# A spiking layer's input copied in step order, its decay mask on ScalarE, a constant first guess, integer router compare, and six warmers left out

## The chip, the cores and the metric

One Trainium2 chip, all 8 cores. Each core works on its own batch row with the same program; the cores exchange nothing. The time is the device time of the slowest core in microseconds. Before the change it is 207.75 us, the median of 3 runs (207.37 to 208.19).

## The reference

Per core x has 512 tokens of 128 channels, and four residual blocks follow each other: a linear attention with a depthwise convolution, a mixture of experts, a spiking block, and the same mixture of experts again. The parts that matter here:

```python
def lif_step(v, x_t):
    v = v + (x_t - v) * TAU_INV          # TAU_INV = 0.5
    s = spike(v - V_TH)                  # V_TH = 1.0
    v = v * (1.0 - s)
    return (v, s)
...
x1 = layernorm(residual + attn_out, ln1_g, ln1_b)
h1 = jnp.einsum('btd,fd->btf', x1, W1) + b1      # F = 512
s1 = lif_scan(h1)                                # 512 steps, one after another
h2 = jnp.einsum('btf,df->btd', s1, W2) + b2
ffn_out = lif_scan(h2)
return layernorm(x1 + ffn_out, ln2_g, ln2_b)
...
scores = xt @ Wg
ew, ei = jax.lax.top_k(scores, K)                # K = 2 of E = 8
ew = jax.nn.softmax(ew, axis=-1)
for e in range(E):
    h = jax.nn.silu(xt @ W1[e]) * (xt @ W3[e])
    out = out + combine[:, e:e + 1] * (h @ W2[e])
```

A LIF layer is a scan over time: with u_t the potential before the reset, u_t = keep_(t-1) * u_(t-1) + x_t / 2, where keep is 0.5 if u < 1 and 0 if not. A spike is u >= 1.

## The kernel before

The 512 tokens are cut into halves A and B of 256. Work is in units: A1 and B1 are the first mixture of experts on either half, A2 and B2 the second. Between them lies the spiking block: the layer `rkv` (3 channel groups) in front, then `ffn` (4 groups of 128 channels, the reference's `h1`), then `out` (1 group, `h2`). Every engine has its program written out by hand in order, and semaphores join them; nothing is scheduled by a tool.

A LIF layer is computed in three parts. First, a half is cut into 16 segments of `LONG` = 16 steps, which are run side by side (`segments`, L1139 to L1149): step i of all segments and 4 groups is one instruction of 4 x 16 values. Each segment starts `WARM_F` = 26 steps early from zero, so a half takes 42 steps, 26 of them warm steps that go to `warm_u` and 16 that go to `f_u` (the trace calls its memory `experts_f`, and `f_u` is a view of it). A step is an update, u = seg_v * 0.5 + x (L1139, a copy for the first), and, but for the last, a reset, seg_v = (u < 1) * u (L1149). Each is a yield of a generator, and each waits for the one before it. The input lies in `f_in` in order of time, so the 16 values of one step are 16 values apart.

Second, the spikes (`ffn_spikes`, L1239) go to TensorE for the next product, which `ffn_out` does. Third, `ffn_check` proves them: `rescan` makes `f_keep` from the potentials (L1169), scans the whole half in time order with it (L1175), and compares the result with the spikes (L1244). For `out` the check `out_check` is all there is: a first pass with the mask of the input itself (`d_keep<-d_in`) as a guess, a second with the mask of the first pass, and a comparison (L1206). TensorE counts the mismatches (`count_wrong`, L454), ScalarE reads the count (L703), and where it is not zero, GpSimd does the half again, step by step (`prove_behind`, `run`); where it is zero, it only signals `proved`. `g_tokens` on TensorE (L550) waits for that and starts the last norm, from which the input of A2 or B2 is made.

VectorE fills its waiting time with steps of the other half's chain: `meanwhile(n)` does n yields of every generator in `running`. During `ffn_check(A)`, `out_check(A)`, the norms of A and unit A2, that is `ffn_b`; in A2 what is left of it is finished by `ffn_b_end` after the product (3, 1) of expert 3.

ScalarE's `ffn_fill` (L742) halves `h1`, adds the bias and writes it from PSUM to `f_in`, one instruction for each of 4 groups; the chain of a half waits for all four. In a unit, ScalarE's `silu` of expert e waits for TensorE's `up`, VectorE multiplies (`hidden`, L1083), TensorE's `down` (L392) follows for the expert before. In A2 ScalarE weighs the outputs (L672) and TensorE adds them up (L404); in A1 and B2 VectorE does both (L1098). The weights come from `route` (L1051 to L1076): the best two scores and their numbers, a cast of the numbers to floats (`best_nof`, L1061), a compare with 0 to 7, a product with the top weights, which ScalarE makes meanwhile. `keep_warm(n)` (L304) issues n matmuls of zeros that nobody reads.

## Time and profile before

| | us |
|---|---|
| median of 3 runs (lowest, highest) | 207.75 (207.37, 208.19) |
| profiled execution, its time | 207.05 |
| profiled execution, span of its slowest core (6) | 205.2 |
| spans of the 8 cores | 203.0 to 205.2 |
| VectorE busy in the span | 153.4 |
| TensorE busy in the span | 158.1 |
| ScalarE busy in the span | 60.6 |
| GpSimd busy in the span | 31.5 |

Unit A1 runs from 29 to 53 us, B1 to 77, the spiking block from there to 147 (its last steps of half B lie inside A2), A2 from 147 to 179, B2 to the end. A group's row gives its busy time, then the mean of one instruction in ns, then its engine's idle time just before it and who ended it. A row of a timeline gives the start, the length, the engine and line, and in brackets the idle time before it and who ended it; lengths of neighbours overlap a little.

### The profile page before, as it was taken

To read this page: it belongs to the slowest core of one execution; us is meant where nothing else is said; L and a number is where in the kernel's file an instruction comes from. 1 tells how busy PE (TensorE), PEld (TensorE's weight loads), DVE (VectorE), ACT (ScalarE), POOL (GpSimd) and SP (SyncE) were. 2 spreads that over 40 slices of the span, in tenths; PEclk is the share of its full clock that TensorE was granted. 3 is DMA by queue.
4 is the path that set the end of the run, shared out by engine and by line. 5 is a ranking of instruction groups with operands and counts; after the bars stand their busy time and mean duration, and the time that the engine had idled before them with its cause. 6 is when DMAs were issued, how large, how long until landed. Compare 5 with 4: busy or idle time off the path is not lost.

```text
span 205.2 us, 3181 instructions; the slowest of 8 cores (203.0 to 205.2 us)
## 1 busy us (share of the span) xinstructions
PE 158.1 (77%) x1004; PEld 124.2 (61%) x1010; DVE 153.4 (75%) x629; ACT 60.6 (30%) x168; POOL 31.5 (15%) x64
## 2 busy tenths in 40 slices
PE   7679969999999997755003973559678979889992
PEld 2359449999999983433001642215478959578991
DVE  2273465866769998988999989997898994547662
ACT  4174103422364541314000060000324344243320
POOL 3236966000200003040000110002200000200000
PEclk9997696999999999999655698588999999999999
DMA  5897000000000000000000000000000000000000
GB/s 99 220 358 256 6 0 0 2 3 0 2 3 0 2 3 0 0 3 0 0 0 0 2 0 3 0 0 0 0 2 3 2 0 5 0 26 0 5 0 26
DMA packets 2818, 5.27 MB, mean 26 GB/s; under 512 B 368, under 2 KB 1648, under 8 KB 2672
## 3 DMA queue, kind: packets, MB, share of 16 engines
q1 hardware_dynamic: 2800, 5.06, 8.3%
q8 instruction: 8, 0.13, 0.3%
q14 instruction: 10, 0.08, 0.1%
HBM read 4.80 MB, written 0.26 MB: 25 GB/s over the span
## 4 chain that ended last, share of the span: by engine, by line
DVE 44%; PE 43%; issue 6%; ACT 2%; POOL 2%; DMA 1%; DVEq 0%; ACTq 0%
PE down_bank L392 11%; DVE seg_v L1149 10%; DVE warm_u L1139 6%; PE down_bank L304 4%; DVE experts_f L1139 3%; PE up_a L292 3%; PE up_b L292 3%; PE up_b L294 3%; PE up_b L293 3%; PE up_a L293 3%; PE up_a L294 3%; PE side L404 2%; DVE hidden L1083 2%; DVE rkv_u L1139 2%; DVE experts_f L1175 2%
## 5 line engine op out<-in xcount | busy, mean ns | idle before, releaser
L304 PE MATMUL down_bank<-warmer 128*128 128x512 bf16 x114 | 35.4, 450 | 3.2 <-ACT wrong_sink L703 1.4
L392 PE MATMUL down_bank<-down_w,hidden 128*128 128x128 f32 x256 | 34.4, 277 | 3.1 <-DVE acc L1098 1.4
L392 PEld LDWEIGHTS down_bank<-down_w,hidden 128*128 128x128 f32 x256 | 31.3, 191 | 4.4 <-issue 3.9
L304 PEld LDWEIGHTS down_bank<-warmer 128*128 128x128 bf16 x119 | 12.9, 113 | 17.6 <-issue 9.3
L1149 DVE SCALAR_TENSOR_TENSOR seg_v<-warm_u 128x64 f32<-128x64 f32 (+2 forms) x106 | 21.4, 214 | 1.2
L454 PE MATMUL side<-mismatch,ones_b 128*1 128x256 bf16 x16 | 3.4, 331 | 22.1 <-DVE mismatch L1206 17.7
L643 ACT ACTIVATE silu<-up_a 128x256 f32<-128x256 f32 x32 | 12.3, 383 | 27.1 <-PE up_a L294 22.5
L292 PE MATMUL up_a<-x_hi,experts_lo 128*128 128x256 f32 x56 | 19.1, 340 | 0.9 <-DVE hidden L1083 0.8
L1083 DVE TENSOR_TENSOR hidden<-silu,up_a 128x256 f32<-128x256 f32 x32 | 13.4, 417 | 7.3 <-ACT silu L643 7.3
L292 PE MATMUL up_b<-x_hi,experts_lo 128*128 128x256 f32 x64 | 18.5, 289 | 0.2 <-DVE hidden L1083 0.2
L293 PE MATMUL up_b<-x_hi,experts_hi 128*128 128x256 f32 x64 | 18.3, 286 | 0.0
L294 PE MATMUL up_b<-x_lo,experts_hi 128*128 128x256 f32 x64 | 18.3, 286 | 0.0
L1083 DVE TENSOR_TENSOR hidden<-silu,up_b 128x256 f32<-128x256 f32 x32 | 13.4, 419 | 4.6 <-ACT silu L643 3.7
L454 PEld LDWEIGHTS side<-mismatch,ones_b 128*1 128x1 bf16 x16 | 1.1, 90 | 25.1 <-DVE mismatch L1206 19.5
L293 PE MATMUL up_a<-x_hi,experts_hi 128*128 128x256 f32 x56 | 16.0, 285 | 0.0
L294 PE MATMUL up_a<-x_lo,experts_hi 128*128 128x256 f32 x56 | 15.9, 285 | 0.0
L643 ACT ACTIVATE silu<-up_b 128x256 f32<-128x256 f32 x32 | 12.3, 384 | 9.7 <-PE up_b L294 9.6
L1139 DVE SCALAR_TENSOR_TENSOR warm_u<-seg_v,f_in 128x64 f32<-128x64 f32 x50 | 13.1, 262 | 0.7
L672 ACT ACTIVATE weighted<-down_bank,comb 128x128 f32<-128x128 f32 x30 | 9.4, 364 | 14.0 <-PE down_bank L392 12.1
L292 PEld LDWEIGHTS up_b<-x_hi,experts_lo 128*128 128x128 f32 x64 | 12.5, 196 | 0.4 <-DVE hidden L1083 0.4
L293 PEld LDWEIGHTS up_b<-x_hi,experts_hi 128*128 128x128 f32 x64 | 12.5, 196 | 0.0
L294 PEld LDWEIGHTS up_b<-x_lo,experts_hi 128*128 128x128 f32 x64 | 12.5, 195 | 0.0
(213 smaller groups left out, 309.2 us busy)
## 6 DMA issues: line engine op xcount, KB each, us to landing
experts_f<-in_experts SPq DMA_DIRECT2D x4, 512.0 KB, 10.1
down_w<-in_down SPq DMA_DIRECT2D x1, 1024.0 KB, 12.5
x_tok<-in_x SPq DMA_DIRECT2D x1, 256.0 KB, 2.9
attn_w<-in_attn_w SPq DMA_DIRECT2D x1, 256.0 KB, 4.9
rkvo_w<-in_rkvo SPq DMA_DIRECT2D x1, 256.0 KB, 10.7
lif_w<-in_lif_w SPq DMA_DIRECT2D x1, 256.0 KB, 11.2
lif_f<-in_lif_w SPq DMA_DIRECT2D x1, 256.0 KB, 12.4
out_x<-moe_out SPq DMA_DIRECT2D x2, 128.0 KB, 1.9
```

Source lines behind the costliest of these rows:

```text
L292: mm(out, w_lo, m_hi, start=True, stop=False)
L293: mm(out, w_hi, m_hi, start=False, stop=False)
L294: return mm(out, w_hi, m_lo, start=False, stop=True)
L304: mm(bank[:], warmer[:, 0:P], warmer[:], start=True, stop=True)
L392: last = mm(down_bank[:, at * C:(at + 1) * C], hidden[:, e % 2, c, j * P:(j + 1) * P], down_w[:, e, c], start=(c == 0), stop=(c == CHUNKS ...
L404: mm(where, ident, flat(weighted[:, e % 2]), start=False, stop=(e == weighed_aside(u) - 1))\
L454: ins = mm(side2[0:1, 0:HN], ones_b[:], mismatch[:, c], start=(c == 0), stop=(last and c == columns[-1]))
L643: activation(silu[:, c, span(u.half)], up_banks[c][0][:, 0:HN], ACT.Silu).then_inc(s.silu_done, 1)
L672: last = activation(weighted[:, e % 2, at], down_bank[:, at * C:(at + 1) * C], ACT.Copy, scale=comb[:, j, e:e + 1])
L1083: v.tensor_tensor(hidden[:, e % 2, c, span(u.half)], silu[:, c, span(u.half)], up_banks[c][1][:, 0:HN], ALU.mult).then_inc(s.gated, 1)
L1139: done[n] = chain.did(v.scalar_tensor_tensor(u_i, seg_v[h][:, c:d, 0:count], HALF, x_i, ALU.mult, ALU.add))
L1149: done[n] = chain.did(v.scalar_tensor_tensor(seg_v[h][:, c:d, 0:count], u_i, V_TH, u_i, ALU.is_lt, ALU.mult))
```

## The change

1. `ffn_fill` writes the input of the `ffn` layer twice: first to a new tile `f_steps` [128, 4, 16, 34], in which the 16 values of one step of a half lie side by side (row: step within its segment; the 34 columns: 2 of zeros, 16 of A, 16 of B), then to `f_in`, now without its warm columns. The chains read `f_steps` and wait for the first four fills; the scans of the check read `f_in` and wait for all eight.
2. `f_keep` is made by ScalarE from the spikes, 0.5 - 0.5 * spike, in one instruction of 4 x 256 values (`ffn_keep`), in place of four on VectorE from the potentials. VectorE does two steps of B's chain in half A, then waits for `kept`. In ScalarE's order it stands behind `ffn_fill(B)` for half A, and behind the first `silu` of expert 4 in A2 for half B.
3. The first pass of `out_check` uses a constant 0.5 (`all_half`, a new memset on GpSimd) as its mask.
4. The cast in `route` goes; the compare reads the integers.
5. `keep_warm(6)` between A2 and B2 goes.

Core of the diff:

```diff
-        f_in = sb("f_in", [P, FCH, WARM_F + N])
+        f_in = sb("f_in", [P, FCH, N])
+
+        F_LEAD = -(-WARM_F // LONG)
+        f_steps = sb("f_steps", [P, FCH, LONG, F_LEAD + N // LONG])
...
             add(A2, E - 2)
             add(A2, E - 1)
-            keep_warm(6)
             features(B2)
...
+                first, last = F_LEAD + h * (HN // LONG), F_LEAD + (h + 1) * (HN // LONG)
+
                 for k in range(FCH):
                     act.wait_ge(to.lif1_ps, k + 1)
-                    activation(f_in[:, k, WARM_F + h * HN:WARM_F + (h + 1) * HN], wide_banks[k][:, 0:HN], ACT.Identity,
+                    activation(f_steps[:, k, :, first:last].rearrange("p r s -> p s r"),
+                               wide_banks[k][:, 0:HN].rearrange("p (s r) -> p s r", r=LONG), ACT.Identity,
                                scale=HALF, bias=half_b1[:, k:k + 1]).then_inc(to.f_filled, 1)
+                for k in range(FCH):
+                    activation(f_in[:, k, span(h)], wide_banks[k][:, 0:HN], ACT.Identity,
+                               scale=HALF, bias=half_b1[:, k:k + 1]).then_inc(to.f_filled, 1)
+
+            def ffn_keep(h):
+
+                act.wait_ge(of_half[h].spiked, 1)
+                activation(f_keep[:, :, h * HN + 1:(h + 1) * HN + 1], f_spike[:, :, span(h)], ACT.Copy,
+                           scale=-HALF, bias=HALF).then_inc(of_half[h].kept, 1)
...
             ffn_fill(B)
+            ffn_keep(A)
             out_fill(A)
...
-            mixture(A2, {4: lambda: out_fill(B), 5: lambda: count_behind(B)})
+            mixture(A2, {(4, 0): lambda: ffn_keep(B), 4: lambda: out_fill(B), 5: lambda: count_behind(B)})
...
+            g.memset(all_half[:], HALF)
...
                 st.did(ins)
-                st.settle()
-                st.did(v.tensor_copy(part(best_nof, u.half), part(best_no, u.half)[:, :, 0:TOP]))
+                meanwhile()
                 st.settle()
                 shape = [P, HT, E]
-                meanwhile()
                 for k in range(TOP):
                     ins = v.tensor_tensor(part(pick[:, k], u.half), expert_no.unsqueeze(1).to_broadcast(shape),
-                                          part(best_nof, u.half)[:, :, k:k + 1].to_broadcast(shape), ALU.is_equal)
+                                          part(best_no, u.half)[:, :, k:k + 1].to_broadcast(shape), ALU.is_equal)
...
-                        x_i = layer.x[:, c:d, first:first + reach:seg]
+                        if layer is ffn:
+
+                            row, at = (i - warm) % LONG, F_LEAD + h * count + (i - warm) // LONG
+                            x_i = f_steps[:, c:d, row, at:at + count]
+                        else:
+                            x_i = layer.x[:, c:d, first:first + reach:seg]
...
             def ffn_check(h, between=nothing):
-                rescan(ffn, h, between=between)
+                between()
+                if h == B:
+
+                    dve.wait_ge(of_half[A].proved, ffn.check + 1)
+                meanwhile(2)
+                dve.wait_ge(of_half[h].kept, 1)
+                dve.wait_ge(of_half[h].f_filled, 2 * FCH)
+                for c in range(FCH):
+                    ins = st.did(scan(ffn, h, c))
+                    meanwhile()
+                st.settle(ins)
...
             def out_check(h):
...
-                rescan(out, h, d_in)
+                if h == B:
+
+                    dve.wait_ge(of_half[A].proved, BEHIND + 1)
+                ins = st.did(v.tensor_tensor_scan(d_u[:, 0, span(h)], all_half[:], d_in[:, 0, span(h)],
+                                                  d_u[:, 0, HN - 1:HN] if h else 0.0, ALU.mult, ALU.add))
+                meanwhile()
+                st.settle(ins)
                 rescan(out, h)
```

What it moves, as each engine's list of instructions in order shows it. VectorE (DVE) behind the end of half A's chain, from `ffn_spikes(A)` on. Before:

```order
L1239 TENSOR_SCALAR f_spike<-experts_f 128x4x256
L1169 TENSOR_SCALAR f_keep<-experts_f 128x256 x4
L1175 SCALAR_TENSOR_TENSOR experts_f<-f_keep,f_in 128x256
L1149 SCALAR_TENSOR_TENSOR seg_v<-warm_u 128x4x16
L1175 SCALAR_TENSOR_TENSOR experts_f<-f_keep,f_in 128x256
```

Now:

```order
L1257 TENSOR_SCALAR f_spike<-experts_f 128x4x256
L1168 SCALAR_TENSOR_TENSOR seg_v<-warm_u 128x4x16
L1158 SCALAR_TENSOR_TENSOR warm_u<-seg_v,f_steps 128x4x16
L1194 SCALAR_TENSOR_TENSOR experts_f<-f_keep,f_in 128x256
L1168 SCALAR_TENSOR_TENSOR seg_v<-warm_u 128x4x16
L1194 SCALAR_TENSOR_TENSOR experts_f<-f_keep,f_in 128x256
```

The four `f_keep` are gone, and a reset and an update of half B's chain stand where they were, ahead of the first scan.

ScalarE (ACT) from the second half's `x1T` to the fill of the `out` layer. Before:

```order
L738 ACTIVATE x1T<-side,consts 128x256
L742 ACTIVATE f_in<-up_a,half_b 128x256 x2
L742 ACTIVATE f_in<-up_b,half_b 128x256 x2
L746 ACTIVATE d_in<-side,half_b 128x256
```

Now:

```order
L740 ACTIVATE x1T<-side,consts 128x256
L746 ACTIVATE f_steps<-up_a,half_b 128x16x16 x2
L746 ACTIVATE f_steps<-up_b,half_b 128x16x16 x2
L750 ACTIVATE f_in<-up_a,half_b 128x256 x2
L750 ACTIVATE f_in<-up_b,half_b 128x256 x2
L756 ACTIVATE f_keep<-f_spike 128x4x256
L760 ACTIVATE d_in<-side,half_b 128x256
```

There are eight fills for four (128x16x16 is the scattered form), and `f_keep` of half A stands between them and `d_in`.

VectorE in A2, around the end of half B's chain; `hidden<-silu,up_a` is the product of c = 0, up_b that of c = 1, of experts 3 and 4. Before:

```order
L1083 TENSOR_TENSOR hidden<-silu,up_a 128x256
L1149 SCALAR_TENSOR_TENSOR seg_v<-experts_f 128x4x16
L1139 SCALAR_TENSOR_TENSOR experts_f<-seg_v,f_in 128x4x16
L1149 SCALAR_TENSOR_TENSOR seg_v<-experts_f 128x4x16
L1083 TENSOR_TENSOR hidden<-silu,up_b 128x256
L1139 SCALAR_TENSOR_TENSOR experts_f<-seg_v,f_in 128x4x16
L1239 TENSOR_SCALAR f_spike<-experts_f 128x4x256
L1169 TENSOR_SCALAR f_keep<-experts_f 128x256 x4
L1175 SCALAR_TENSOR_TENSOR experts_f<-f_keep,experts_f,f_in 128x256 x4
L1244 SCALAR_TENSOR_TENSOR mismatch<-experts_f,f_spike 128x1024
L1083 TENSOR_TENSOR hidden<-silu,up_a 128x256
L1083 TENSOR_TENSOR hidden<-silu,up_b 128x256
L1169 TENSOR_SCALAR d_keep<-d_in 128x256
L1175 SCALAR_TENSOR_TENSOR d_u<-d_keep,d_u,d_in 128x256
```

Now:

```order
L1097 TENSOR_TENSOR hidden<-silu,up_a 128x256
L1158 SCALAR_TENSOR_TENSOR experts_f<-seg_v,f_steps 128x4x16
L1168 SCALAR_TENSOR_TENSOR seg_v<-experts_f 128x4x16
L1158 SCALAR_TENSOR_TENSOR experts_f<-seg_v,f_steps 128x4x16
L1097 TENSOR_TENSOR hidden<-silu,up_b 128x256
L1257 TENSOR_SCALAR f_spike<-experts_f 128x4x256
L1194 SCALAR_TENSOR_TENSOR experts_f<-f_keep,experts_f,f_in 128x256 x4
L1272 SCALAR_TENSOR_TENSOR mismatch<-experts_f,f_spike 128x1024
L1097 TENSOR_TENSOR hidden<-silu,up_a 128x256
L1097 TENSOR_TENSOR hidden<-silu,up_b 128x256
L1282 SCALAR_TENSOR_TENSOR d_u<-all_half,d_u,d_in 128x256
L1188 TENSOR_SCALAR d_keep<-d_u 128x256
```

Half B's chain ends one step earlier, ahead of the product (3, 1), and between spikes and scans VectorE has no instruction left; the mask of the input is gone from the second layer.

## Rows read from the trace of the kernel before

**Rows 1.** The page: busy time and share of each engine, and granted TensorE clock, 40 slices.

```profile
PE 158.1 (77%) x1004; PEld 124.2 (61%) x1010; DVE 153.4 (75%) x629; ACT 60.6 (30%) x168; POOL 31.5 (15%) x64
...
PEclk9997696999999999999655698588999999999999
```

**Rows 2.** Groups of instructions, shapes apart: busy us, mean ns | idle before them.

```profile
L1149 DVE SCALAR_TENSOR_TENSOR seg_v<-warm_u 128x64 f32<-128x64 f32 x70 | 15.4, 220 | 0.7
...
L1139 DVE SCALAR_TENSOR_TENSOR warm_u<-seg_v,f_in 128x64 f32<-128x64 f32 x50 | 13.1, 262 | 0.7
...
L1139 DVE SCALAR_TENSOR_TENSOR experts_f<-seg_v,f_in 128x64 f32<-128x64 f32 x32 | 8.7, 271 | 0.8
L1149 DVE SCALAR_TENSOR_TENSOR seg_v<-experts_f 128x64 f32<-128x64 f32 x30 | 8.0, 268 | 0.8
...
L608 ACT ACTIVATE experts_hi<-experts_f 128x1024 fp32r<-128x1024 f32 x4 | 4.0, 1048 | 2.3 <-DMA experts_f<-in_experts 2.3
```

**Rows 3.** VectorE's timeline: start us, length us, engine, line, operation, operands.

```profile
96.20 0.21 DVE L1143 COPY warm_u<-f_in 128x64 f32<-128x64 f32 x1
...
116.14 0.49 DVE L959 BATCH_NORM_STATS2 ln_a_stats<-side 128x6 f32<-128x128 f32 x2
...
123.41 0.21 DVE L1143 COPY warm_u<-f_in 128x64 f32<-128x64 f32 x1
```

**Rows 4.** ScalarE's timeline, the fills of both halves.

```profile
95.10 0.90 ACT L742 ACTIVATE f_in<-up_b,half_b 128x256 f32<-128x256 f32 x2
...
121.41 0.90 ACT L742 ACTIVATE f_in<-up_a,half_b 128x256 f32<-128x256 f32 x2 [0.79 <-PE up_a L511]
122.28 0.91 ACT L742 ACTIVATE f_in<-up_b,half_b 128x256 f32<-128x256 f32 x2
```

**Rows 5.** VectorE's timeline, from half A's spikes to the norm.

```profile
124.87 0.69 DVE L1239 TENSOR_SCALAR f_spike<-experts_f 128x1024 bf16<-128x1024 f32 x1
...
126.28 0.68 DVE L1175 TENSOR_TENSOR_SCAN experts_f<-f_keep,f_in 128x256 f32<-128x256 bf16 x1
...
132.74 0.29 DVE L1169 TENSOR_SCALAR d_keep<-d_in 128x256 bf16<-128x256 f32 x1
...
133.12 0.68 DVE L1175 TENSOR_TENSOR_SCAN d_u<-d_keep,d_in 128x256 f32<-128x256 bf16 x1
...
139.99 0.50 DVE L959 BATCH_NORM_STATS2 ln_g_stats<-side 128x6 f32<-128x128 f32 x2 [1.14 <-PE side L551]
```

**Rows 6.** VectorE's timeline in the routers of A1 and B1, and TensorE's in B2.

```profile
36.61 0.17 DVE L1061 CAST best_nof<-best_no 128x4 f32<-128x4 uint32 x1
36.81 0.26 DVE L1066 TENSOR_TENSOR pick<-consts,best_nof 128x16 f32<-128x16 f32 x2
...
58.30 0.26 DVE L1072 TENSOR_TENSOR pick<-pick,top_w 128x16 f32<-128x16 f32 x2 [0.32 <-ACT top_w L660]
...
187.64 0.80 PE L392 MATMUL down_bank<-down_w,hidden 128*128 128x128 f32 x5 [0.42 <-DVE acc L1098]
```

**Rows 7.** VectorE's timeline at the end of half B's chain, and ScalarE's `silu` there.

```profile
159.78 0.27 DVE L1139 SCALAR_TENSOR_TENSOR experts_f<-seg_v,f_in 128x64 f32<-128x64 f32 x1
...
161.50 2.67 DVE L1175 TENSOR_TENSOR_SCAN experts_f<-f_keep,experts_f,f_in 128x256 f32<-128x256 bf16 x4
...
160.65 0.38 ACT L643 ACTIVATE silu<-up_a 128x256 f32<-128x256 f32 x1 [0.16 <-PE up_a L294]
```

**Rows 8.** TensorE's timeline between A2 and B2, and VectorE's operand for it.

```profile
178.02 0.70 PE L404 MATMUL side<-weighted,consts 128*128 128x256 f32 x2 [0.28 <-ACT weighted L672]
178.78 1.24 PE L304 MATMUL down_bank<-warmer 128*128 128x512 bf16 x5
179.85 0.38 PE L298 MATMUL side<-consts,resn 128*128 128x128 f32 x2
...
177.74 0.60 DVE L971 TENSOR_SCALAR resn<-res,ln_res_mv,ln_res_rstd 128x128 f32<-128x128 f32 x2 [1.14 <-POOL ln_res_rstd L800]
```

**Rows 9.** GpSimd's timeline, one small instruction.

```profile
144.71 0.21 POOL L805 TENSOR_TENSOR ln_res_shift<-ln_res_shift,ln_res_rstd 128x2 f32<-128x2 f32 x1
```

More of the change, by code:

```diff
@@ L8 @@
 Unit = namedtuple("Unit", "no moe half")
-Layer = namedtuple("Layer", "check x u keep spike warm")
+Layer = namedtuple("Layer", "check x lead u keep spike warm")
 class Steps:
@@ L788, in _ @@
             g.memset(rkv_in[:, :, 0:WARM_RKV], 0.0)
-            st.did(g.memset(f_in[:, :, 0:WARM_F], 0.0))
+            st.did(g.memset(f_steps[:, :, :, 0:F_LEAD], 0.0))
             st.settle()
@@ L863, in run @@
                 with pool.Fori(0, HN) as t:
-                    g.tensor_tensor(u_now, kept, layer.x[:, :, bass.ds(t + (layer.warm + start), 1)], ALU.add)
+                    g.tensor_tensor(u_now, kept, layer.x[:, :, bass.ds(t + (layer.lead + start), 1)], ALU.add)
                     pool.drain()
@@ L1183, in rescan @@
                     meanwhile()
-                between()
                 if h == B:
```

16 lines of the change are left out of this document (8 added, 8 removed).

## Prediction

> **What bounds the kernel now.** I read the page first, then the groups by shape, then VectorE's timeline against ScalarE's and TensorE's. On the page [rows 1] no engine is full (TensorE 77%, VectorE 75%), so the limit changes by stage, and the row of granted clocks shows where: it falls to 5 and 6 tenths in slices 20 to 23, about 97 to 118 us, where TensorE has nothing to do while VectorE runs the segment chains. That stage, from the end of unit B1 (77 us) to unit A2 (147 us), is VectorE's; A2 (147 to 179 us) alternates between VectorE and TensorE; A1, B1 and B2 are TensorE's, apart from one wait each.
>
> A segment step is one of two small instructions [rows 2]. With every operand in runs of 16 values (`seg_v<-warm_u`) it takes 220 ns. With one operand read at a stride of 16 values (`warm_u<-seg_v,f_in`) it takes 262 ns, with input and output at that stride 271 ns, with both reads strided 268 ns. So stride costs 42 to 51 ns per step and only once, whichever operands have it. This is the price on which half of the change rests.
>
> **Warm steps of half A.** Of the 41 update steps of a half (the first is a copy), 25 are warm: they write `warm_u`, which is already in runs, and after the change they read `f_steps` in runs too. 25 x (262 - 220) = **-1.05 us**. All of them lie between the copy at 96.20 us [rows 3] and the statistics of x1 at 116.14 us, on an engine that does not stop, so they count in full.
>
> **The other 16 steps** write `experts_f` at a stride of 16 as before; only their read becomes dense. No row has a strided output alone. Bounds: 0 (271 stays) and -51 ns (220). The strided output added only 9 ns to an instruction that had a strided read, which speaks for it being the cheaper of the two, but it could as well be hidden behind the read; I take -20 ns, in between. Two such steps lie ahead of 116.14: **-0.04**.
>
> **The fills** now go to `f_steps` with each value 136 bytes from the last, and four dense fills follow for `f_in`. Four old fills take 0.47 us each and end at 96.00 and 123.19 us [rows 4]; the chains start at 96.20 and 123.41 [rows 3]. ScalarE writing at a stride is in no row. Bounds by the nearest rows: nothing, or VectorE's 42 ns per 64 values, which is 0.16 us per fill of 256. I take 0.04 per fill, from the 9 ns that a strided output added (9 x 4 = 36 ns). Half A: 0.16 in all, covered by the 0.20 between 96.00 and 96.20: **0**. Half B: from the statistics at 116.14 to the last fill are 7.05 us of small steps over POOL, ScalarE and TensorE that get no shorter; with 0.16 and the wait the copy comes 7.24 after instead of 7.27: **-0.03**. VectorE's own work before it shrinks by 12 x 0.02, so here VectorE begins to wait for ScalarE, and what the later steps save before the copy is lost. The four dense fills run behind: ScalarE is free 1.72 us (four starts 0.43 apart [rows 4]) after the last `f_steps` fill, while the spikes come some 2 us after it, so `ffn_keep` is not held; the margin is 0.3. Then two more steps of A and two warm ones of B: **-0.12**.
>
> **f_keep, half A.** Today the spikes start at 124.87, four instructions make `f_keep`, and the scans start at 126.28 [rows 5]: 1.41 us. Now: 0.69 for the spikes, then ScalarE over 128x1024 from immediates, for which the copy of experts of that size is the row (1048 ns [rows 2]), and two handovers of 0.05: 1.84, **+0.43**. VectorE puts two steps of B's chain into the gap and then stands.
>
> **First pass of the second layer.** `d_keep<-d_in` and the step behind it go: 132.74 to 133.12 [rows 5], **-0.38**. Between scans and the last comparison eight warm steps remain, 8 x 42 ns: **-0.34**. VectorE then waits 1.14 us at 139.99 for TensorE, a chain (count, read, branch, product) that starts from the comparison; it moves along with it. TensorE's nine warmers before `count_out(A)` still end ahead of it. From 139.99 to `x_lo` at 146.8 the time is set by POOL, ScalarE and TensorE: no change, and steps that become shorter only leave VectorE idle.
>
> **Router cast.** The cast at 36.61 and the compare at 36.81 are 0.20 apart [rows 6]. The compare reads the integers instead; the cast read the same ones at the same cost as its neighbours. In A1 and B2 TensorE stands before `down(1)` for the first weighted sum (0.42 of idle before 187.64 in B2 [rows 6]), and the top weights are there in time: **-0.40** for the two. In B1 nothing: the pick at 58.30 waits 0.32 for `top_w` anyway. In A2 it is on VectorE's path up to the weights: **-0.20**, and eight strided-output steps ahead of them **-0.16**.
>
> **A2, half B's check.** Here the move of `f_keep` loses. By the count of steps the chain now ends one step earlier (the last step at 159.78 [rows 7] was alone in its slot), but ScalarE takes `ffn_keep(B)` only behind `silu` of expert 4, at 160.65, which waits for TensorE, full by then. 160.65 + 0.38 + 1.05 and two handovers give scans at 162.13 instead of 161.50: **+0.63**, and there is no chain left to fill it. The constant first pass gives 0.40 back (0.38 in half A, with a step behind it): **+0.23** together.
>
> **Warmers before B2.** They start at 178.78 and B2's transposes at 179.85 [rows 8]. Their operand is written by 178.34, and the last add of A2 ends at 178.72, so they can start at 178.75: **-1.10**. The pause on TensorE that then remains is the one for `x_hi`, some 0.6 us; warmers covered none of it before.
>
> The longer memset on POOL (`all_half`) falls between 2.3 and 5.0 us, where POOL idles.
>
> **Sum:** -1.05 - 0.04 - 0.03 - 0.12 + 0.43 - 0.38 - 0.34 - 0.40 - 0.36 + 0.23 - 1.10 = **-3.16 us**. Against the profiled execution (207.05 us, span 205.2) that is 203.9; the median of the three runs is 0.7 higher, so 207.75 - 3.16 = **204.6 us**. With the dearest bounds of steps and fills the sum is -2.0, with the cheapest -3.6.
>
> **Rivals.**
>
> 1. *A strided write costs as much as a strided read.* Then the 16 steps save nothing (+0.24), and each fill takes 0.16 more: half A's chain starts 0.44 later, half B's 0.48 later than in my sum. -3.16 + 1.16 = -2.0, **205.75 us**. For it: 262, 268 and 271 ns are nearly one number, as if any stride set the rate. Against it: 9 ns for the output. The Trainium skill, page SBUF — State Buffer, section Specifications (TRN2), says that SBUF works in 16-byte lines and that moving to a new line each time costs; it makes no exception for writes or for ScalarE, so it speaks for this rival and against the change's new fill, whose every value lands in another line.
>
> 2. *The clock falls once the six warmers are gone.* In the slices of B2 TensorE is busy at nine tenths of the clock or more [rows 1]. If the pause took it to the lower level for 2 us of that work, it would cost 2 us more at half rate: **206.6 us**. Against it: the pause is 0.6 us behind a stretch that is full, and it was there before.
>
> 3. *The other side, by the guess.* If a constant 0.5 were a worse first guess than `d_in`, one wrong spike in one core would send POOL through its loop of 256 steps with at least four instructions each, at 0.2 us at least (the shortest in [rows 9]): over **400 us**. It decides from one mismatch. Against it: with the reference's own numbers half of the second layer's input never passes 0.70 and its potential never reaches 1 in any row, so both guesses are exact.
>
> 4. *The other side, by the fill.* Above about 1.0 us per scattered fill, 0.56 more than now, both chains wait 4 x 0.56 each, less the margin of 0.2 and the 0.2 that the sum holds: about +4.2, so +1.0 in all, **208.8 us**. It needs more than three times the price of a strided read. Between rival 1 and this one lies the case of no change.
>
> **Chances.** My sum 0.62; rival 1 0.22; rival 2 0.06; rival 3 0.01; rival 4 0.02; a loss between rivals 1 and 4, 0.07. About 0.5% (1 us) is what a measurement of this kernel tells from no change. The forecast, rival 1 and half of rival 2 are faster by more: 0.88; half of rival 2 and the case in between are no change: 0.09; 0.03 is slower. The range goes from the cheapest bounds, with some spread of a median of three, 203.7, to beyond rival 1, 206.3.
>
> **What would show it.** `warm_u<-seg_v,f_steps` at 220 ns, and `experts_f<-seg_v,f_steps` between 220 and 271; the latter with the fills of `f_steps` (0.47 or up to 0.63) decides rival 1. The first copy from `f_steps` should start without idle before it, the second with a short wait for ScalarE. Scans 1.84 us behind the start of A's spikes, and a gap of over 0.6 us on VectorE between B's spikes and scans, with ScalarE's `silu` ahead of `f_keep`. Transposes of B2 within 0.1 us of the last add, at a granted clock of 1.00. I am wrong if the gap behind B's spikes does not open, if the warm steps stay near 262, or if a redo loop runs.

## The result and the profile after

The changed kernel takes 205.06 us (median of 4 runs) beside 207.81 us for the one before on the same chip: a ratio of 0.987, 95% interval 0.983 to 0.992. It is faster by 1.3%, or 2.75 us where 3.16 were forecast, and the time lies in the predicted range. The mean span over all eight cores and all executions is 204.1 us before (204.0 to 204.3 on the four chips that the experiments used) and 201.3 us after; it is used below as a steadier measure than the slowest core, though between executions of one kernel it too varies by some 0.5 us. Executions in which a whole die is slowed are left out of the ratios and mean spans, while the medians of the change and of kernels 1, 2, 7, 8, 9 and 11 hold one or two of them (without these kernel 11 is at 202.7 us, and the others move by 0.1 us at most).

The page of the slowest core (core 2), answering to [rows 1]:

```profile
PE 157.2 (77%) x1004; PEld 123.2 (61%) x1004; DVE 149.0 (73%) x615; ACT 66.6 (33%) x178; POOL 31.7 (16%) x65
...
PEclk9787599999999999996855599876999999999999
```

The groups by shape of the same core (busy us, mean ns of one, idle before), answering to [rows 2]:

```profile
L1168 DVE SCALAR_TENSOR_TENSOR seg_v<-warm_u 128x64 f32<-128x64 f32 x70 | 15.4, 221 | 0.7
L1158 DVE SCALAR_TENSOR_TENSOR warm_u<-seg_v,f_steps 128x64 f32<-128x64 f32 x50 | 11.0, 219 | 0.7
L1158 DVE SCALAR_TENSOR_TENSOR experts_f<-seg_v,f_steps 128x64 f32<-128x64 f32 x32 | 8.5, 265 | 0.8
...
L746 ACT ACTIVATE f_steps<-up_a,half_b 128x256 f32<-128x256 f32 x4 | 2.7, 730 | 2.1 <-PE up_a L514 2.0
L756 ACT ACTIVATE f_keep<-f_spike 128x1024 bf16<-128x1024 bf16 x2 | 2.1, 1054 | 0.8 <-DVE f_spike L1257 0.8
L750 ACT ACTIVATE f_in<-up_a,half_b 128x256 f32<-128x256 f32 x4 | 1.6, 468 | 0.0
```

VectorE lost 4.4 us of work and ScalarE took on 6.0. The warm steps fell from 262 to 219 ns. The steps that still write at a stride fell only from 271 to 265: a strided output costs nearly what a strided read costs. A fill that scatters its 256 values takes 0.73 us (0.69 to 0.74 by core) where the dense one behind it, like that of [rows 4], takes 0.47.

The rest is read stage by stage. Each row below is the distance between two starts on VectorE's timeline, the same in all eight cores within 0.05 us unless a second number is given.

| from .. to | before, us | after, us | forecast | measured |
|---|---|---|---|---|
| x_lo of A1 .. its comb | 6.02 (7.1 on three cores) | 5.87 (6.9 on two, 6.1 on one) | -0.20 | -0.15 |
| x1 statistics of A .. its first copy | 7.03 (8.4, 8.3 on two cores) | 7.29 (8.4, 8.8 on two) | 0 | +0.26 |
| that copy .. x1 statistics of B | 19.92 | 18.90 | -1.09 | -1.02 |
| x1 statistics of B .. its first copy | 7.26 | 7.42 (8.6 on one) | -0.03 | +0.16 |
| that copy .. spikes of A | 1.46 | 1.33 | -0.12 | -0.13 |
| spikes of A .. last comparison | 10.46 | 10.18 | -0.29 | -0.28 |
| last comparison .. norm statistics | 4.66 to 4.76 | 3.45 to 5.13 | 0 | -1.2 to +0.5 |
| norm statistics .. x_lo of A2 | 6.79 | 6.76 | 0 | -0.03 |
| x_lo of A2 .. spikes of B | 13.27 | 12.42 | -0.36 | -0.85 |
| spikes of B .. x_lo of B2 | 20.60 | 20.00 (21.6 on one) | -0.87 | -0.60 |
| x_lo of B2 .. its comb | 5.92 | 5.77 | -0.20 | -0.15 |

Core 6, ScalarE's and VectorE's timelines at the end of half B (start us, length us), with the chain's end and the late mask; they answer to [rows 7]:

```profile
156.11 0.69 DVE L1257 TENSOR_SCALAR f_spike<-experts_f 128x1024 bf16<-128x1024 f32 x1
158.43 2.68 DVE L1194 TENSOR_TENSOR_SCAN experts_f<-f_keep,experts_f,f_in 128x256 f32<-128x256 bf16 x4 [1.64 <-issue]
...
157.01 0.38 ACT L645 ACTIVATE silu<-up_a 128x256 f32<-128x256 f32 x1 [0.16 <-PE up_a L297]
157.29 1.05 ACT L756 ACTIVATE f_keep<-f_spike 128x1024 bf16<-128x1024 bf16 x1
```

The scans start 2.32 us behind the spikes (1.41 before): ScalarE has `silu` of expert 4 in front of the mask, as foreseen, and VectorE stands 1.64 us. The last step that stood alone in its slot is gone, so the spikes come 0.30 earlier, but `silu` does not: the gap opened by that much more.

The row from `x_lo` of A2 to the spikes of B fell by 0.85 us, which is more than the lengths of the steps explain. Where the step's length hardly changed, the instruction behind it may still start earlier. Here is a step that writes `experts_f` at a stride and the product of the unit behind it, first with the strided read (kernel 4 below, core 3), then with the dense one (the change, core 3):

```profile
156.45 0.28 DVE L1145 SCALAR_TENSOR_TENSOR experts_f<-seg_v,f_in 128x64 f32<-128x64 f32 x1
156.64 0.41 DVE L1089 TENSOR_TENSOR hidden<-silu,up_b 128x256 f32<-128x256 f32 x1
...
154.98 0.27 DVE L1158 SCALAR_TENSOR_TENSOR experts_f<-seg_v,f_steps 128x64 f32<-128x64 f32 x1
155.12 0.41 DVE L1097 TENSOR_TENSOR hidden<-silu,up_b 128x256 f32<-128x256 f32 x1
```

Over all cores the product starts 0.19 us behind the step's start with the strided read and 0.14 behind it with the dense one. The step's own reset, which needs its result, starts 0.30 behind it either way. Five such places lie in this row, and kernel 4 shows it 0.21 longer. With 0.34 for the cast (kernel 8) and 0.30 for the step that ended early, that is the whole 0.85.

**The clock decides a good part of which core is slowest.** The larger bracketed numbers of the table are stretches in which TensorE had the half clock. They are not all: `x_lo` of A1 comes at 28.4 us on one core and at 30.9 on another, and of the 2.2 us by which core 2 is above the mean span, 1.4 lie ahead of that point and 1.2 ahead of A's first copy. Here TensorE's second pair of products of half A, `up_b`, on core 6 and on core 2, and the copy that waits for it on core 2:

```profile
92.72 1.03 PE L514 MATMUL up_b<-x1T,lif_w 128*128 128x256 f32 x4
...
94.82 1.91 PE L514 MATMUL up_b<-x1T,lif_w 128*128 128x256 f32 x4
...
97.53 0.19 DVE L1162 COPY warm_u<-f_steps 128x64 f32<-128x64 f32 x1 [1.67 <-ACT f_steps L746]
```

And in A2, TensorE on core 5: it stands 1.73 us for the comparison that comes late because of the mask, and 1.4 us after the count has begun its products grow from 0.28 to 0.41. Below it the granted clock in windows of 2 us (window, length, PE busy, clock), for core 5 and then for core 6, whose clock held:

```profile
162.70 0.60 PE L457 MATMUL side<-mismatch,ones_b 128*1 128x256 bf16 x4 [1.73 <-DVE mismatch L1272]
...
163.81 0.28 PE L296 MATMUL up_a<-x_hi,experts_hi 128*128 128x256 f32 x1
...
164.30 0.41 PE L296 MATMUL up_b<-x_hi,experts_hi 128*128 128x256 f32 x1
```

```profile
162.00:164.00 2.00, 1.30 (x10) 1.00 0.00 0
164.00:166.00 2.00, 2.00 (x12) 0.50 0.00 0
...
162.00:164.00 2.00, 1.57 (x12) 1.00 0.00 0
164.00:166.00 2.00, 2.00 (x17) 1.00 0.00 0
```

Core 5 loses 1.59 us there. Before the change that wait was 1.16 us on all cores and none lost its clock in this place.

The row "last comparison .. norm statistics" is the clock too. Its last part is TensorE's three warmers and four products ahead of the statistics, at half clock on all eight cores before (core 3 below) and at full clock on cores 3, 4 and 5 after (core 5 below). These are the cores with the shortest times in this row, 3.45 to 3.92 us.

```profile
137.22 1.46 PE L304 MATMUL down_bank<-warmer 128*128 128x512 bf16 x3 [1.38 <-ACT wrong_sink L703]
...
135.75 0.82 PE L307 MATMUL down_bank<-warmer 128*128 128x512 bf16 x3 [1.38 <-ACT wrong_sink L705]
```

### The profile page after: what moved, and what is told of

Read it like the earlier page. It is cut to its first block, busy times and chain, and to the rows that moved or that the text cites. A ratio compares the mean times of both kernels' runs of the same rounds, so it can differ in the third digit from the quotient of the medians.

```text
span 203.3 us, 3172 instructions; the slowest of 8 cores (199.0 to 203.3 us)
## 1 busy us (share of the span) xinstructions
PE 157.2 (77%) x1004; PEld 123.2 (61%) x1004; DVE 149.0 (73%) x615; ACT 66.6 (33%) x178; POOL 31.7 (16%) x65
## 4 chain that ended last, share of the span: by engine, by line
PE 47%; DVE 33%; ACT 6%; issue 6%; POOL 4%; DMA 2%; DVEq 0%; ACTq 0%
PE down_bank L395 13%; DVE seg_v L1168 6%; DVE warm_u L1158 3%; PE down_bank L307 3%; PE up_b L295 3%; PE up_a L295 3%; PE up_b L297 3%; PE up_b L296 3%; PE side L407 3%; PE up_a L296 2%; PE up_a L297 2%; PE side L301 2%; DVE experts_f L1194 2%; DVE rkv_u L1158 2%; DMA x_tok<-in_x 2%
## 5 line engine op out<-in xcount | busy, mean ns | idle before, releaser
L307 PE MATMUL down_bank<-warmer 128*128 128x512 bf16 x113 | 34.8, 453 | 2.7 <-ACT wrong_sink L705 1.4
L307 PEld LDWEIGHTS down_bank<-warmer 128*128 128x128 bf16 x113 | 12.4, 114 | 17.2 <-issue 9.6
L645 ACT ACTIVATE silu<-up_a 128x256 f32<-128x256 f32 x32 | 12.3, 383 | 27.5 <-PE up_a L297 22.9
L295 PEld LDWEIGHTS up_b<-x_hi,experts_lo 128*128 128x128 f32 x64 | 12.0, 188 | 0.3 <-DVE hidden L1097 0.3
L296 PEld LDWEIGHTS up_b<-x_hi,experts_hi 128*128 128x128 f32 x64 | 12.0, 188 | 0.0
L295 PEld LDWEIGHTS up_a<-x_hi,experts_lo 128*128 128x128 f32 x56 | 10.6, 189 | 2.2 <-DVE hidden L1097 1.5
```

Source lines behind the costliest of these rows:

```text
L295: mm(out, w_lo, m_hi, start=True, stop=False)
L296: mm(out, w_hi, m_hi, start=False, stop=False)
L307: mm(bank[:], warmer[:, 0:P], warmer[:], start=True, stop=True)
L645: activation(silu[:, c, span(u.half)], up_banks[c][0][:, 0:HN], ACT.Silu).then_inc(s.silu_done, 1)
```

## Experiments

Each edit is against the changed kernel unless it says otherwise. The time of the change is 205.06 us, ratio 0.987 (0.983 to 0.992). The mean span of the change is 201.3 us. The kernels ran on four chips, each beside the kernel before, whose mean span there is 204.0 to 204.3 us; the ratios are against it.

**1. Warmers put back.**

```diff
             add(A2, E - 1)
+            keep_warm(6)
             features(B2)
```

> The change with the six warmers between units A2 and B2 put back; nothing else differs. Theory: TensorE runs them after the last add of A2 and the transposes of B2 stand behind them, so B2 and everything after starts 6 x 0.18 = 1.1 us later: 206.15 us beside 205.05 for the change, transposes 1.0 to 1.1 us behind the last add, and the gap to the first product of B2 (waiting for x_hi) as long as without them. Rival: the transposes wait for something else by now, and the warmers are nearly free: 205.05 to 205.35. Second rival: the warmers hold the clock, and without them the change shows a half clock in B2 on some cores: then this kernel is no slower than the change.

206.61 us, ratio 0.993 (0.990 to 0.997), mean span 202.7. From B's spikes to `x_lo` of B2 it is 21.29 us on six cores instead of 20.00 (22.9 on two, which lost their clock behind the pause of 1.73 us). TensorE's timeline with the warmers (core 3), and without them in the change (core 6):

```profile
175.17 0.70 PE L407 MATMUL side<-weighted,consts 128*128 128x256 f32 x2 [0.28 <-ACT weighted L675]
175.71 1.46 PE L307 MATMUL down_bank<-warmer 128*128 128x512 bf16 x6
177.00 0.38 PE L301 MATMUL side<-consts,resn 128*128 128x128 f32 x2
177.95 0.36 PE L373 MATMUL up_a<-x_hi,experts_lo 128*128 128x256 f32 x1 [0.56 <-ACT x_hi L651]
```

```profile
174.74 0.70 PE L407 MATMUL side<-weighted,consts 128*128 128x256 f32 x2 [0.28 <-ACT weighted L674]
175.28 0.38 PE L301 MATMUL side<-consts,resn 128*128 128x128 f32 x2
176.23 0.36 PE L373 MATMUL up_a<-x_hi,experts_lo 128*128 128x256 f32 x1 [0.57 <-ACT x_hi L650]
```

From the last add to the transposes 1.83 us against 0.54: the warmers cost 1.29 us and hid nothing, for the wait for `x_hi` is 0.56 with them and 0.57 without. [Rows 8] showed five of the six, and I took the transposes to start behind the add's end, while they start 0.54 behind its beginning; hence 1.10. Rival 2 falls: in the change, without the warmers, the granted clock reads 1.00 on all eight cores from 175 to 190 us.

**2. The fill turned round.** ScalarE reads PSUM at a stride and writes runs.

```diff
-                    activation(f_steps[:, k, :, first:last].rearrange("p r s -> p s r"),
-                               wide_banks[k][:, 0:HN].rearrange("p (s r) -> p s r", r=LONG), ACT.Identity,
+                    activation(f_steps[:, k, :, first:last],
+                               wide_banks[k][:, 0:HN].rearrange("p (s r) -> p r s", r=LONG), ACT.Identity,
```

> The change with the f_steps fill turned round: ScalarE walks PSUM at a stride of 16 values and writes runs of 16 values, where the change reads PSUM in order and writes every value 136 bytes from the last. Theory (the write's scatter costs, not a read from PSUM): the fill falls from 0.72 to about 0.47 us, the first copy of each half comes 0.26 us (A) and 0.14 us (B) earlier behind the x1 statistics: 204.7 us. Rival (any stride costs ScalarE the same, as with VectorE): the fill stays near 0.72 and the time at 205.05. Third case: a strided PSUM read costs more than the scattered write, fill over 0.8 us, time over 205.3.

The groups by shape (core 0):

```profile
L746 ACT ACTIVATE f_steps<-up_a,half_b 128x256 f32<-128x256 f32 x4 | 1.8, 478 | 1.6 <-PE up_a L514 1.6
L750 ACT ACTIVATE f_in<-up_a,half_b 128x256 f32<-128x256 f32 x4 | 1.7, 470 | 0.0
```

The fill costs 0.48 us, like a dense one: the whole 0.25 was in the scattered write, none in the strided read of PSUM. The copies come 7.03 and 7.17 us behind the statistics, 0.26 and 0.25 earlier. Yet the time is 205.26 us, ratio 0.990 (0.987 to 0.993), mean span 201.35: no gain. In its profile five cores of eight (one in the change's) show 21.6 us from B's spikes to `x_lo` of B2, and four (two) over 8 us ahead of A's first copy. In this profile the half clock took what the fill gave; one profile does not show that it does so in the other executions. The Trainium skill, page SBUF — State Buffer, section Specifications (TRN2), has SBUF in 16-byte lines with a penalty for each new one: the write agrees. The Trainium skill, page PSUM — Partial Sum Buffer, section Specifications (TRN2), has 8-byte lines and says that non-contiguous patterns slow matmuls; ScalarE's reads, each in another line, show no such cost here (478 against 470 ns).

**3. Half B's mask on VectorE.**

```diff
-            mixture(A2, {(4, 0): lambda: ffn_keep(B), 4: lambda: out_fill(B), 5: lambda: count_behind(B)})
+            mixture(A2, {4: lambda: out_fill(B), 5: lambda: count_behind(B)})
...
+                    for c in range(FCH):
+                        ins = st.did(keep_of(ffn, f_u, h, c))
+                    st.settle(ins)
```

> The change with the f_keep mask of half B alone made by VectorE again, in four instructions straight behind the spikes; half A's stays on ScalarE. Theory: in the change VectorE stands 1.6 us between B's spikes and its scans because ScalarE takes the mask only behind silu of expert 4; with it back the scans start 1.41 us behind the start of the spikes instead of 2.33, and the 0.9 us carries through to unit B2, so 204.15 us. Rival: TensorE sets the pace of this part of A2, and the scans' earlier start is only waited out behind them: 204.9 to 205.1.

203.65 us, ratio 0.983 (0.980 to 0.986), mean span 199.9. VectorE and TensorE on core 1:

```profile
155.83 0.69 DVE L1257 TENSOR_SCALAR f_spike<-experts_f 128x1024 bf16<-128x1024 f32 x1
156.43 0.90 DVE L1188 TENSOR_SCALAR f_keep<-experts_f 128x256 bf16<-128x256 f32 x4
157.36 2.68 DVE L1194 TENSOR_TENSOR_SCAN experts_f<-f_keep,experts_f,f_in 128x256 f32<-128x256 bf16 x4
...
161.35 0.60 PE L457 MATMUL side<-mismatch,ones_b 128*1 128x256 bf16 x4 [0.93 <-DVE mismatch L1277]
```

The scans start 1.53 us behind the spikes, TensorE's wait is 0.93, and `x_lo` of B2 comes 19.19 us behind the spikes on all eight cores: 0.81 gained everywhere, and no core at 21.6. The mean span fell by 1.4; the mask is 0.8 of it, and the clock that no core lost in this place can be some 0.4 (an estimate: 1.6 us on 11 of 48 cores, counted below).

**4. Without the step-major copy.** One set of dense fills into a padded `f_in`, read by the steps at a stride, as before the change.

```diff
-                            x_i = f_steps[:, c:d, row, at:at + count]
+                        x_i = layer.x[:, c:d, first:first + reach:seg]
```

> The change without the step-major copy: one set of dense fills (f_in with its padding, as before), and the segment steps read f_in at a stride of 16; mask on ScalarE, constant first pass, router and warmers stay as in the change. Theory: 25 warm steps of A (43 ns each) +1.07, 16 other steps (6 ns each) +0.1, eight warm steps behind the spikes of A +0.34, eight steps in A2 +0.05, and the dense fills give back 0.26 in half A and about 0.14 in half B: +1.15, 206.2 us. Rival: the longer fills ate the whole gain of the copy, 205.0 to 205.3.

205.94 us, ratio 0.994 (0.991 to 0.997), mean span 202.3: the copy is worth about 1 us, near the 1.15 expected. The stages say where: +1.02 between A's copy and B's statistics, +0.12 ahead of A's spikes, +0.30 from the spikes to the last comparison, and -0.26 and -0.17 for the fills. Two more I had not expected at this size: +0.12 between the norm statistics and `x_lo` of A2, and +0.21 from there to B's spikes, where I had +0.05. All of them give +1.3.

**5. Dense fill and half B's mask on VectorE together** (edits 2 and 3).

> The change with both edits that gained or might: the f_steps fill reads PSUM at a stride and writes runs, and half B's mask is VectorE's. Theory: the two gains add, since one lies ahead of the copies (0.26 in half A, 0.25 in half B behind the x1 statistics) and the other behind B's spikes (0.8), and no core shows the half clock in A2 that the dense write alone met on five cores: 203.65 - 0.5 = 203.15 us. Rival: as with the dense write alone, the shorter front moves the chip into a half clock elsewhere and the fills' gain is not seen: 203.6 or more.

203.80 us, ratio 0.984 (0.980 to 0.988), mean span 199.9. The rival held in its number: beside kernel 3 (203.65, mean span 199.9) no gain is seen. Its mechanism is not shown. In this profile three of eight cores lost 1.5 us ahead of A's first copy and two lost 1.1 to 1.2 ahead of B's, but in kernel 3's four and two did, so no more were lost here. The copies come 0.26 and 0.25 us earlier on every core that kept its clock; why the time does not show it stays open, and six executions of each kernel can hardly tell 0.5 us of mean span.

**6. Warmers in the wait.** Six warmers before `count_ffn(B)`, in a bank that is free there.

```diff
-            mixture(A2, None, {4: lambda: count_ffn(B), (4, 1): lambda: ffn_out(B),
+            mixture(A2, None, {4: lambda: (pe.wait_ge(s.wrong_read, check_no(BEHIND, B)), keep_warm(6, side2), count_ffn(B)), (4, 1): lambda: ffn_out(B),
```

> The change with six warmers on TensorE in the 1.73 us in which it waits for half B's comparison (before count_ffn(B) in A2); the mask stays with ScalarE, so the wait itself stays. Theory: the late mask costs twice, by its own 0.8 us on every core and, on the cores whose granted clock falls behind this gap, 1.57 us more; with the gap filled no core shows 21.5 us from B's spikes to x_lo of B2, all show 20.0, and the time is 204.8 us or less. Rival: the fall of the clock there has nothing to do with the gap (it comes to one core or another whatever stands there): some of the eight cores still show 21.5, and the time stays at 205.05 or, if the warmers delay the count, rises.

204.58 us, ratio 0.986 (0.982 to 0.990), mean span 201.2. TensorE's timeline, core 3:

```profile
161.30 1.46 PE L307 MATMUL side<-warmer 128*128 128x512 bf16 x6
163.20 0.60 PE L457 MATMUL side<-mismatch,ones_b 128*1 128x256 bf16 x4 [0.44 <-DVE mismatch L1272]
```

All eight cores show 19.98 to 20.02 us from B's spikes to `x_lo`; the late mask is as late as before. Over all profiles here, with the pause of 1.73 us 11 of 48 cores lost 1.6 us in this place; with 0.93 us left (kernels 3, 5, 10, 11 and 12) none of 40 did. So the late mask costs twice: 0.8 us on every core, and on some the clock. That the warmers alone prevent it is weaker: none of eight cores lost it here, and at 11 in 48 that would come about by chance one time in eight. The effect on the time (0.5 us) is within the intervals, and the mean span (201.2 beside 201.3) shows none.

**7. The count moved behind the first product of expert 5.**

```diff
-            mixture(A2, None, {4: lambda: count_ffn(B), (4, 1): lambda: ffn_out(B),
+            mixture(A2, None, {(5, 0): lambda: count_ffn(B), (4, 1): lambda: ffn_out(B),
```

> The change with TensorE's count of half B's comparison moved behind the first product of expert 5, so that it no longer waits for the late mask; the mask stays with ScalarE. Theory: TensorE's wait of 1.73 us shrinks to below 1 us, and what the late mask cost comes back in part: 204.3 us. Rival: the next thing on TensorE, down(4), waits for VectorE's gate products of expert 4, which stand behind the scans and the comparison, so the gap only moves: 204.9 to 205.2.

205.78 us, ratio 0.992 (0.989 to 0.995), mean span 202.0: not better, and by the mean span 0.7 us worse. TensorE, core 3:

```profile
161.96 0.38 PE L295 MATMUL up_a<-x_hi,experts_lo 128*128 128x256 f32 x1 [2.06 <-DVE hidden L1097]
162.87 0.60 PE L457 MATMUL side<-mismatch,ones_b 128*1 128x256 bf16 x4
```

The rival's mechanism is the true one, and the time is beyond its range. The wait moved to the first product of expert 5, whose bank VectorE frees with the gate product of expert 4, behind scans and comparison; it is 2.06 us now, the stretch to `x_lo` is 20.53 us, and on five cores 22.0.

**8. The router's cast put back.** The cast and a settle, and the compare reads `best_nof`.

> The change with the router's cast from integer to float put back. Theory: 0.2 us each in A1, B2 and A2, nothing in B1: +0.6, 205.65 us; from x_lo to comb of B2 5.92 us again instead of 5.77. Rival: the top weights are the later of the two, and the cast is hidden: 205.05 to 205.2.

205.94 us, ratio 0.993 (0.990 to 0.996), mean span 202.1. `comb` in A2 comes 0.35 us later (forecast 0.20: the compare waits for the cast to settle), in A1 0.15 and in B2 0.14. Together 0.6; the rest of the 0.8 by the mean span is in no stage that I measured.

**9. The constant first pass undone.** `rescan(out, h, d_in)` in place of the scan over `all_half`.

> The change with the second layer's first pass as before: its decay mask from d_in, one more instruction and one more step of B's chain behind it in half A. Theory: +0.38 in half A (ahead of the comparison, with everything behind it moving along) and +0.40 in half B: 205.85 us, and from B's spikes to x_lo of B2 20.4 instead of 20.0 us. Rival: in half B the instruction falls into a wait of VectorE for TensorE, and only half A's counts: 205.4.

205.51 us, ratio 0.989 (0.985 to 0.993), mean span 201.6. +0.34 in half A, as expected, and +0.36 in half B from spikes to `x_lo`. But the spikes of B come 0.13 us earlier here, because one step of B's chain more was done in half A, and ScalarE's mask does not: 0.13 of the 0.36 is a longer gap that gives this back, and the pass itself costs 0.23 behind the scans, not 0.40. No core in this profile lost its clock in A2.

**10. Both masks on VectorE**, with the dense fill.

```diff
-            ffn_keep(A)
...
+                for c in range(FCH):
+                    ins = st.did(keep_of(ffn, f_u, h, c))
+                meanwhile(2 if h == A else 0)
```

> The f_steps fill that writes runs, and the mask of both halves made by VectorE. Against the kernel with half B's mask alone on VectorE (203.65 to 203.8 us). Theory: A's scans start about 1.5 us behind the spikes instead of 1.82, but two steps of B's chain that VectorE did while it waited now lie behind the mask, so the scans start at 1.53 + 2 x 0.3 = 2.1: the time is 0.3 longer at this place, and those steps are not gained elsewhere, since they were done either way: 204.0 us. Rival (by the sum of the prediction, in which ScalarE's mask cost 0.43 on the path): 0.3 to 0.4 us faster, 203.4.

202.84 us, ratio 0.977 (0.972 to 0.982), mean span 199.2. The scans start 1.81 us behind A's spikes, the same to 0.01 as with the mask on ScalarE. Both of my expectations for this place were wrong: VectorE's timeline (core 3) shows why.

```profile
122.11 0.69 DVE L1256 TENSOR_SCALAR f_spike<-experts_f 128x1024 bf16<-128x1024 f32 x1
122.72 0.89 DVE L1187 TENSOR_SCALAR f_keep<-experts_f 128x256 bf16<-128x256 f32 x4
123.53 0.21 DVE L1167 SCALAR_TENSOR_TENSOR seg_v<-warm_u 128x64 f32<-128x64 f32 x1
123.78 0.23 DVE L1157 SCALAR_TENSOR_TENSOR warm_u<-seg_v,f_steps 128x64 f32<-128x64 f32 x1
123.92 0.68 DVE L1193 TENSOR_TENSOR_SCAN experts_f<-f_keep,f_in 128x256 f32<-128x256 bf16 x1
```

The four masks take 0.81 start to start, and the second step overlaps the scan. With ScalarE's mask the same two steps stand ahead of 0.73 us of waiting. So in half A the two ways cost the same as long as these two steps stay ahead of the scans: VectorE needs 0.81 + 0.39 us for masks and steps, ScalarE's mask takes as long, and the steps go into its shadow. VectorE's mask with the steps behind the scans is what the kernel before the change has, 1.41 us; it was not tried in the changed kernel, so the rival's 0.3 to 0.4 us is not refuted for that order. That this kernel is 1.0 us below kernel 5 is not from the start of the scans; two cores, not three, lost their clock ahead of A's first copy in its profile, and the intervals of the two touch. It stays open.

**11. More warmers ahead of x1.** Kernel 5 with

```diff
-            keep_warm(10)
+            keep_warm(15)
             ffn_in(A)
```

> The dense f_steps fill and half B's mask on VectorE, and five more warmers on TensorE (15 instead of 10) ahead of the transposes of x1 in half A, where it stands 1.55 us waiting for ScalarE. Theory: on two to four of the eight cores of every kernel here the granted clock falls to half in this stretch, and the first copy then comes 8.2 to 8.8 us behind the x1 statistics instead of 7.0; if the pause is what brings the fall, all eight cores show 7.0 to 7.1, and the slowest core gains 0.5 to 1.3: 203.1 us or less. Rival: the fall comes to some cores anyway, only earlier or later, and where it does the five warmers take twice their 0.22 us each and hold the transposes: 203.8 or more.

203.49 us, ratio 0.976 (0.971 to 0.982), mean span 199.0. TensorE, core 3:

```profile
86.39 3.40 PE L307 MATMUL down_bank<-warmer 128*128 128x512 bf16 x15
90.27 0.44 PE L301 MATMUL side<-consts,k_tok 128*128 128x128 f32 x2 [0.47 <-ACT k_tok L698]
```

The pause fell from 1.55 to 0.47 us, and all eight cores show 7.02 to 7.05 us from the statistics to A's first copy. In the profiles of the change and of kernels 1 to 10, 85 of 88 cores have the 1.55 us pause, and 29 of them lost 0.9 to 1.5 us there. On the other three the ten warmers ran in part at half clock (3.3 us for 2.3) and reached nearly to the transposes (0.16 to 0.21 us of pause), and none of them lost any.

Two cores still lose 1.2 us in half B. There the pause ahead of the transposes of x1 differs from core to core, since the warmers in front of it take 2.97 us where the clock is back at full and up to 4.0 where it is not yet. TensorE in the change, core 1, whose copy came 8.61 us behind the statistics, and core 6, with 7.43:

```profile
116.96 0.44 PE L301 MATMUL side<-consts,k_tok 128*128 128x128 f32 x2 [1.62 <-ACT k_tok L698]
...
116.98 0.44 PE L301 MATMUL side<-consts,k_tok 128*128 128x128 f32 x2 [0.39 <-ACT k_tok L698]
```

Over the change and kernels 1 to 12, all 16 cores with a pause of 1.58 to 1.69 us lost their clock behind it, three of four with 1.49 or 1.50 did, and none of 84 with 1.44 or less; before the change three cores with 1.48 or 1.49 kept it. The two of kernel 11 had 1.61 and 1.62.

**12. Warmers in the long wait.** Kernel 11 with `keep_warm(30)` behind `ffn_in(A)`, where TensorE stood 15 us.

> The kernel with dense f_steps fills, half B's mask on VectorE and 15 warmers ahead of the transposes of x1, and 30 more warmers on TensorE behind the products of half A, in the 15 us in which it has nothing to do while VectorE runs the segment chains (6.6 us at full clock, 13 at half). Theory: the clock then does not fall there, the count, the transposes and the products of half B run at full clock, no core shows 8.3 us instead of 7.2 from the x1 statistics of half B to its first copy, and the slowest core gains 0.5 to 1.2 over the kernel without them (202.7 to 203.5): 202.3 us or less. Rival: the stretch behind the wait is VectorE's and its cost falls on other cores or later stages instead: 202.7 to 203.5. Third case: the added work makes the clock fall elsewhere, in A2 or B2: over 203.5.

202.29 us, ratio 0.972 (0.969 to 0.976), the best here. Every core shows 7.15 to 7.21 us from the x1 statistics of B to its first copy. Mean span 199.0, no less than kernel 11's; what shrank is the distance from the mean to the slowest core (1.4 us on average over its runs, 2.0 in kernel 11). Granted clock on core 4:

```profile
96.00:100.00 4.00, 3.83 (x18) 1.00 0.00 0
100.00:104.00 4.00, 0.00 (x0) 0.78 0.00 0
104.00:108.00 4.00, 0.00 (x0) 0.50 0.00 0
108.00:112.00 4.00, 3.41 (x13) 0.50 0.02 4
112.00:116.00 4.00, 3.39 (x16) 0.94 0.01 2
```

The clock still falls in this wait, only some us later, so the expected mechanism is not what happened. In kernel 11 the same core reads 0.50 up to 112 us, 0.79 in the next 4 us and 1.00 from 116 us on as well. What differs is the pause ahead of the transposes of half B: 0.19 to 1.19 us on the eight cores here. Elsewhere 19 of 96 cores lost their clock in this place, so none of eight would come about by chance one time in six; that the 30 warmers brought it is not shown. Against kernel 11 alone the difference in time is within the intervals; against the change (0.987, 0.983 to 0.992) it is not, but the difference to the change is that of all four edits.

## Why the prediction was right or wrong

- **Warm steps:** right. 43 ns each; with the two ahead of the statistics -1.02 against -1.09.
- **The other 16 steps:** the length was mis-sized, 6 ns less each, not 20. A strided output costs 45 of the 51 ns; the 9 ns that it added to a strided read meant that stride is paid once, not that it is the cheap one. I had written that sentence myself and then taken the middle. What they gave in A2 was still 0.21 (0.16 in the sum): not by their length, but because an instruction of another chain starts 0.045 earlier behind them. That the sum came out near is luck.
- **The fills:** the step that failed. 0.25 us each instead of 0.04, and above the dearest bound too (0.16). Half A +0.26 instead of 0, half B +0.16 instead of -0.03, so +0.45 in all. Rival 1's mechanism is the true one (kernel 2). Its price was too high (+1.16 with the steps) because the fills overlap: start to start a scattered one costs about 0.06 more, and only the last counts in full. The copy of A starts behind 0.16 us of waiting for ScalarE, where I had none.
- **f_keep in half A, first pass, eight warm steps:** right in sum, -0.28 against -0.29; kernel 9 gives 0.34 for the pass. The +0.43 for ScalarE's mask is +0.41, but it buys something that the sum did not name: the two steps of B's chain that VectorE does in the meantime. With VectorE's mask and the same two steps (kernel 10) the scans start as late.
- **Router cast:** right in place, too small in A2 (0.35, not 0.20), since the cast stood between two settles, and too large in A1 and B2 (0.15 each, not 0.20).
- **A2:** the gap opened as foreseen, by `silu` of expert 4, and larger: +0.92 instead of +0.63. The difference is the step that ended early, which I named and priced at nothing: 0.30 us ahead of the spikes, given back behind them. My own terms there give 162.18, not 162.13, so 0.68. Half B's first pass is 0.23 (0.40; kernel 9). Gap, pass and warmers give +0.92 - 0.23 - 1.29 = -0.60, the measured difference.
- **Warmers before B2:** right in kind, 1.29 instead of 1.10.
- **Norm statistics in half A:** "it moves along with it" was wrong. TensorE's warmers and products there were at half clock on all cores before; after the change some get full clock. That is worth up to 1.2 us on a core and 0.4 on average over the eight, and nothing in my sum stood for it.
- **Rival 2** looked for the clock at the wrong place. Not the pause where warmers were removed but the one that the late mask lengthened brought the half clock, at 1.6 us a core. **Rivals 3 and 4** did not occur: no redo loop ran, and a fill stays far from 1.0 us.

The table's terms without the clock come to -2.79 us; the mean span fell by 2.8, the slowest core's time by 2.75. In the profiles the clock's own terms nearly cancel on average (-0.4 ahead of the norm statistics, +0.15 ahead of B's first copy, +0.2 in A2). Both this and that the slowest core follows the mean so closely is luck in part: which core loses its clock, and where, changes from kernel to kernel by as much as any term here. So is the nearness of 205.06 to 204.6: the fills, half B's first pass and the casts of A1 and B2 came out some 0.75 us dearer than forecast, and the cast of A2, the warmers and the steps some 0.4 cheaper.

## What to carry to other kernels

An operation handed to an idler engine is worth what its queue position allows: behind a `silu` that waits for TensorE it came 0.8 us late, and the wait that it lengthened on TensorE cost the clock on top. When a layout is changed for the reader's sake, scatter on the side that is free: here ScalarE read PSUM at a stride for nothing and paid 0.25 us per 256 scattered values in SBUF, though the gain of turning the fill round is seen in the stages and not in the time. With eight cores and a slowest-core metric, read every core stage by stage before costing an edit; a warmer was pure cost where its successor was ready, and in the pause of 1.55 us ahead of products that a chain waits for, five of them ended a loss of 0.9 to 1.5 us on one core in three.

## What was not expected of the hardware

- At the same instruction and the same wait, some cores lose the clock and others don't: 11 of 48 behind the 1.73 us pause in A2, 29 of 85 behind the 1.55 us pause in half A, none behind those shortened to 0.93, 0.44 and 0.47 us. What picks the core in these two places was not tried. In half B it goes with the length of the pause: all 16 cores from 1.58 us on, none of 84 up to 1.44.
- VectorE's instruction with a dense read in place of a strided one, its output strided as before, is hardly shorter (265 ns for 271), but an instruction that does not need its result starts 0.14 us behind it instead of 0.19.
- The granted clock falls to 0.50 (1.2 GHz) and the products of half A then take 1.91 us for four instead of 1.03; two fills of ScalarE then last 1.59 us instead of 1.22, although it only waits for the products.
- A strided read of PSUM by ScalarE is free (478 against 470 ns), the same pattern as a write to SBUF costs half as much again (718 ns).
